# The last sum of a graph network: who issues the load of x + h, and what the small loads wait for

## The chip, the cores and the metric

The kernel runs on one core of a Trainium2 chip. The metric is device time in microseconds (us) of one execution. A core has five engines with instruction streams of their own: TensorE (PE in the profile, its weight loads PEld), VectorE (DVE), ScalarE (ACT), GpSimd (POOL) and SyncE (SP). Each has a sequencer, which handles registers, waits and the issue of DMAs (SPq, ACTq, POOLq in the rows); 16 DMA engines move the data between HBM and the core's memory.

## The reference

A graph of 50,000 nodes with 128 features and 50,000 edges (`src`, `dst`, sorted by `dst`). Two normalised blocks stand one behind the other:

```
h = relu(layernorm(x));  x = x + gnn(h, edges, edge_attr)     # two layers of messages, over both directions of every edge
h = relu(layernorm(x));  x = x + (h + segment_sum(h[src], dst))
```

The change touches only the second line: for each node, x + h plus the sum of h over the sources of its edges.

## The kernel before

The program runs six phases one behind the other: tables and index work (`setup_phase`), encoders of nodes and edges (`dense_phase`), two message layers (`flow_phase`), the second normalisation (`norm_phase`, which writes h to `h_tab` and x + h to `xh_tab` in HBM), and the last sum (`last_phase`, lines 1300 to 1453). Only `last_phase` is changed.

The last sum goes through the edges in 560 steps, called spans here: a chunk of up to 128 edge records that belong to one block of 128 nodes. 8 spans make a turn, and 70 turns run in a loop on every engine (the first is written out). For span j of turn k:

- SP (lines 1325 to 1349) reads a word of the table `stab` into a register (line 1339; one word serves two spans), waits until the buffer `meta[:, j]` is free (line 1344) and issues the small load of the 128 edge records, 16 bytes each, into `sp_meta` (line 1345, 2 KB).
- POOL (line 1359) issues an indirect load: for each of the 128 edges the row `h_tab[src]`, 512 bytes, into `sp_nbr`.
- DVE makes a matrix of zeros and ones out of the edges' places in the block (`sp_oh`, line 1372).
- PE multiplies twice into one of four PSUM banks: x + h of the block, `sp_xh`, by the identity matrix (line 1420), and the one-hot matrix by the gathered rows (line 1421). The semaphore `summed` then goes up by one; it starts at 8.
- DVE adds the bank to the running sum of the block, `sp_acc` (line 1384); the semaphore `added` goes up by one.
- ACT (lines 1427 to 1443) reads a word of the table `sdst` (line 1434, one for two spans), waits for `added` (1439) and for the store of four spans earlier (1440), and stores the block, 64 KB, to `out` (line 1441; the last 16 blocks go to a side buffer). ACT does nothing else in this phase.

x + h comes in turns: `load_own(k)` (lines 1328 to 1333) reads the first block of turn k from the table `sblock`, waits until the previous such load has landed, and loads 8 blocks, 512 KB, into a quarter of the ring `sp_xh`, which holds four turns. SP issues `load_own(k + 1)` in turn k, behind its second small load. Of the other buffers there are 8 each (`sp_meta`, `sp_nbr`, `sp_oh`, `sp_acc`), so that SP in turn k works for spans that PE reaches about a turn later. DVE's sum waits, beside its bank, until the store of 8 spans earlier has landed (line 1380).

No planner orders this phase: each engine's stream is as the code has it, and the semaphores alone tie the streams together.

Of the kernel before, what the change touches and what calls it, by code (L numbers as in the profile page):

```python
# [11 lines left out]
P = 128  # L12
# [5 lines left out]
NS = 2 * NB  # L18
# [15 lines left out]
SL = 8  # L34
# [1265 lines left out]
def last_phase(nc, g, he, h_tab, xh_tab, side, out):  # L1300
    with ExitStack() as ctx:
        q = Pools(nc, ctx)
        meta = q.sb("sp_meta", [P, SL, 4])
        xh = q.sb("sp_xh", [P, 2 * HELD, P])
# [7 lines left out]
        marked, summed, added = q.sem("span_marked"), q.sem("span_summed"), q.sem("span_added")  # L1312
        xh_in = q.sem("xh_in")
# [6 lines left out]
        def all_turns(eng, body):  # L1320
            turns = eng.value_load(g["turns2"][0:1, 1:2], min_val=2, max_val=SPANS // SL)
            body(0, True)
            with eng.Fori(1, turns) as k:  # L1323
                body(k, False)

        @block.sync
        def _(sp):
            def load_own(k):
                block_at = sp.value_load(g["sblock"][0:1, bass.ds(k, 1)], min_val=0, max_val=NS)  # L1329
                sp.wait_ge(xh_in, k * 16)  # L1330
                sp.nop(nofuse=True)
                sp.dma_start(xh[:, bass.ds((k % 4) * SL, SL), :],  # L1332
                             xh_tab[bass.ds(block_at * P, SL * P), :].rearrange("(t p) f -> p t f", p=P)).then_inc(xh_in, 16)

            def body(k, first):
                if first:
                    sp.dma_start(xh[:, 0:SL, :], xh_tab[0:SL * P, :].rearrange("(t p) f -> p t f", p=P)).then_inc(xh_in, 16)
                for j in range(0, SL, 2):
                    word = sp.value_load(g["stab"][0:1, bass.ds(k * (SL // 2) + j // 2, 1)], min_val=0, max_val=TMAX * 2048 - 1)  # L1339
                    for i in range(2):  # L1340
                        chunk = nc.s_assert_within(sp.snap(word >> 11 if i else word & 2047), 0, TMAX - 1)  # L1341
                        if not first:
                            sp.wait_ge(added, k * SL + (j + i + 1 - SL))
                            sp.nop(nofuse=True)
                        sp.dma_start(meta[:, j + i, :], he_v[:, bass.ds(chunk, 1), META:META + 4].rearrange("p a f -> p (a f)")).then_inc(span_in[j + i], 16)  # L1345
                    if j == 0:
                        load_own(k + 1)

            all_turns(sp, body)

# [74 lines left out]
        @block.scalar  # L1425
        def _(act):
            for j in range(PUTS):
                act.sem_inc(put[j], 16)
            split = act.value_load(g["turns2"][0:1, 0:1], min_val=2, max_val=SPANS // SL)
            turns = act.value_load(g["turns2"][0:1, 1:2], min_val=2, max_val=SPANS // SL)  # L1430

            def body(k, first, to, rows):
                for j in range(0, SL, 2):
                    word = act.value_load(g["sdst"][0:1, bass.ds(k * (SL // 2) + j // 2, 1)], min_val=0, max_val=(1 << 20) - 1)
                    for i in range(j, j + 2):
                        at = nc.s_assert_within(act.snap(word >> 10 if i > j else word & 1023), 0, rows - 1)
                        act.wait_ge(added, k * SL + (i + 1))
                        if not first or i >= PUTS:
                            act.wait_ge(put[i % PUTS], k * (SL // PUTS * 16) + (i // PUTS + 1) * 16)
                        act.nop(nofuse=True)  # L1440
                        act.dma_start(to[bass.ds(at * P, P), :], acc[:, i, :]).then_inc(put[i % PUTS], 16)

            body(0, True, out, NS - 2)
            with act.Fori(1, split) as k:
                body(k, False, out, NS - 2)
            with act.Fori(split, turns) as k:
                body(k, False, side, SIDE + SL)
            for j in range(PUTS):
                act.wait_ge(put[j], turns * (SL // PUTS * 16) + 16)
                act.nop(nofuse=True)  # L1450
            act.dma_start(out[SPLIT * P:N, :], side[0:N - SPLIT * P, :]).then_inc(put[0], 16)
            act.wait_ge(put[0], turns * (SL // PUTS * 16) + 32)
            act.nop(nofuse=True)
# [65 lines left out]
```

## Time and profile before

| | us |
|---|---|
| median of 3 runs | 5838.76 (5829.12 to 5848.93) |
| the profiled execution | 5835.23 |
| its span, first to last instruction | 5833.4 |
| first instruction of the last sum | 4992.9 |
| last issue of the last sum (out<-side) | 5827.9 |

The last sum is thus the last 840 us of the span. The profile is one execution; times in its rows are us from the start of the span, so all rows of this phase lie at 4993 or later. An issue row of a sequencer tells when the DMA instruction started and how long the sequencer held it, not when the data landed. A timeline merges equal instructions in a row: its length then goes from the first one's start to the last one's end, waits between them included.

### The profile page before, as it was taken

How to read it: one execution, taken by the hardware profiler on the slowest of the kernel's cores; microseconds unless marked ns; L12 is line 12 of the kernel's file. 1: busy time of each engine (PE TensorE's matmuls, PEld its weight loads, DVE VectorE, ACT ScalarE, POOL GpSimd, SP SyncE). 2: the span in 40 equal slices, each digit the busy share in tenths (PEclk: the TensorE clock that was granted, in tenths of full speed). 3: DMA queues.
4: the chain of work that ended last, by engine and by line, in shares of the span. 5: the costliest groups of instructions: out<-in, count | busy, mean ns of one | idle time of the engine just before them, and what ended most of it. 6: DMA issues, size and time to landing. Idle time of an engine off the chain costs nothing. (4 is left out here: it accounts for less than half of the span.)

```text
span 5833.4 us, 148634 instructions
## 1 busy us (share of the span) xinstructions
PE 4358.3 (75%) x27793; PEld 3390.9 (58%) x27794; DVE 3436.6 (59%) x11598; ACT 2234.6 (38%) x6540; POOL 3343.1 (57%) x3447
## 2 busy tenths in 40 slices
PE   8437777678887999999999788888898200467666
PEld 2113333334444888888888788888888200355555
DVE  8925455557775666666655555555565788433333
ACT  0024344446664555555555444444444444000000
POOL 0014444446666777777777677777777100466666
PEclk9767788889998999999999999999999655555666
DMA  9963333335555888888777667776666677555555
GB/s 384 426 205 124 122 126 135 125 135 185 186 186 173 229 233 230 227 234 234 232 232 227 168 183 179 178 182 181 181 184 182 202 246 248 150 137 133 135 136 134
DMA packets 1120453, 1127.25 MB, mean 193 GB/s; under 512 B 201546, under 2 KB 994356, under 8 KB 1112074
## 3 DMA queue, kind: packets, MB, share of 16 engines
q1 hardware_dynamic: 883658, 757.42, 41.7%
q0 software_dynamic: 122112, 277.60, 18.5%
q10 hardware_dynamic: 114640, 91.77, 4.9%
q8 instruction: 13, 0.21, 0.0%
q14 instruction: 30, 0.25, 0.0%
HBM read 581.47 MB, written 545.84 MB: 193 GB/s over the span
## 5 line engine op out<-in xcount | busy, mean ns | idle before, releaser
L974 POOL DMA_INDIRECT l_nbr<-t,l_rec x2080 | 2025.1, 974 | 668.9 <-issue 577.4
L1359 POOL DMA_INDIRECT sp_nbr<-h_tab,sp_meta x560 | 530.1, 947 | 737.8 <-DMA sp_meta<-he 596.3
L823 POOL DMA_INDIRECT he<-rec_d,pos x392 | 392.9, 1002 | 952.2 <-ACT rec_s L626 858.7
L1420 PE MATMUL sp_ps<-sp_xh,ident 128*128 x1120 | 389.6, 447 | 688.0 <-DMA sp_nbr<-h_tab,sp_meta 575.4
L996 DVE TENSOR_TENSOR l_nbr<-l_nbr,l_rec 128x256 f32<-128x256 f32 x1040 | 440.3, 424 | 775.2 <-DMA l_nbr<-t,l_rec 774.3
L1060 PE MATMUL l_s_ps<-l_oh,l_msg 128*128 128x128 f32 x4160 | 663.2, 282 | 131.2 <-ACT l_msg L1116 128.0
L1420 PEld LDWEIGHTS sp_ps<-sp_xh,ident 128*128 128x128 f32 x1120 | 262.0, 290 | 795.5 <-issue 793.9
L1116 ACT ACTIVATE l_msg<-l_pre 128x256 f32<-128x256 f32 x1040 | 435.4, 419 | 708.4 <-DVE l_pre L1005 681.1
L1050 PE MATMUL l_pre_ps<-l_own,l_oht 128*128 128x128 f32 x4160 | 694.5, 290 | 4.0 <-DMA l_own<-t 4.0
L1060 PEld LDWEIGHTS l_s_ps<-l_oh,l_msg 128*128 128x128 f32 x4160 | 549.3, 192 | 175.1 <-ACT l_msg L1116 170.4
L1016 DVE SCALAR_TENSOR_TENSOR l_acc<-l_acc,pkeep,l_s_ps 128x256 f32<-128x256 f32 x1038 | 495.5, 477 | 128.9 <-PE l_s_ps L1062 95.2
L1050 PEld LDWEIGHTS l_pre_ps<-l_own,l_oht 128*128 128x128 f32 x4160 | 550.7, 193 | 4.6 <-DMA l_own<-t 4.5
L1071 PE MATMUL l_r_ps<-l_acc,fq 128*128 128x128 f32 x2080 | 463.1, 304 | 116.8 <-ACT l_res L1123 71.6
L1005 DVE TENSOR_TENSOR l_pre<-l_pre_ps,l_nbr 128x256 f32<-128x256 f32 x1040 | 437.1, 420 | 175.2 <-PE l_pre_ps L1050 165.0
L1384 DVE SCALAR_TENSOR_TENSOR sp_acc<-sp_acc,skeep,sp_ps 128x128 f32<-128x128 f32 x559 | 194.3, 348 | 478.6 <-PE sp_ps L1421 455.8
L990 DVE TENSOR_TENSOR l_oh<-iota,l_rec 128x256 f32<-128x256 f32 x1040 | 438.4, 422 | 50.4 <-DMA l_rec<-he 41.6
L823 POOL DMA_INDIRECT he<-rec_s,pos x392 | 386.4, 986 | 119.5 <-issue 117.1
L660 PE MATMUL ht_ps<-ident,h 128*128 128x128 f32 x392 | 79.0, 335 | 465.3 <-ACT h L581 465.3
L1109 ACT ACTIVATE l_oht<-l_oht_ps 128x256 f32<-128x256 bf16 x1040 | 399.3, 384 | 26.6 <-PE l_oht_ps L1040 24.2
L1073 PE MATMUL l_r_ps<-l_acc,cdiag 128*128 128x128 f32 x2080 | 403.1, 276 | 0.0
L1072 PE MATMUL l_r_ps<-l_own,f 128*128 128x128 f32 x2080 | 403.1, 276 | 0.0
L1071 PEld LDWEIGHTS l_r_ps<-l_acc,fq 128*128 128x128 f32 x2080 | 312.3, 190 | 152.1 <-issue 98.4
(248 smaller groups left out, 8816.5 us busy)
## 6 DMA issues: line engine op xcount, KB each, us to landing
l_rec<-he SPq DMA_DIRECT2D x520, 264.0 KB
he<-wide SPq DMA_DIRECT2D x65, 2080.0 KB, 49.2
l_own<-t SPq DMA_DIRECT2D x1040, 128.0 KB
t<-l_res SPq DMA_DIRECT2D x520, 192.0 KB
t<-t_sb SPq DMA_DIRECT2D x98, 768.0 KB, 8.2
sp_xh<-xh_tab SPq DMA_DIRECT2D x71, 512.0 KB
out<-sp_acc ACTq DMA_DIRECT2D x544, 64.0 KB
l_nbr<-t,l_rec POOLq DMA_INDIRECT x2080
```

The lines of the kernel that those rows point to most:

```text
L823: pool.indirect_dma_start(he[:, :], bass.IndirectOffsetOnAxis(ap=pos[s][:, to + t:to + t + 1], axis=0), rec[s][:, t, :], None).then_inc(ou ...
L974: pool.indirect_dma_start(nbr[:, c, :], None, t_in[0:NP, :].rearrange("r (a f) -> (r a) f", f=P), bass.IndirectOffsetOnAxis(ap=rec[:, c, m ...
L990: v.tensor_tensor(oh[:, 2 * j:2 * j + 2, :], g["iota1"][:, :].unsqueeze(1).broadcast_to([P, 2, SUB]), rec[:, 2 * j:2 * j + 2, key:key + 1] ...
L996: v.tensor_tensor(nbr[:, 2 * j:2 * j + 2, :], nbr[:, 2 * j:2 * j + 2, :], rec[:, 2 * j:2 * j + 2, term_at:term_at + P], ALU.add).then_inc( ...
L1005: v.tensor_tensor(pre[:, j % 2, :], pre_ps[:, j % 2, 0:2 * P], nbr[:, 2 * j:2 * j + 2, :].rearrange("p c f -> p (c f)"), ALU.add).then_inc ...
L1016: v.scalar_tensor_tensor(acc[:, j % RING, :], old, g["pkeep"][:, bass.ds(p, 1)], s_ps[:, j % 2, 0:2 * P], ALU.mult, ALU.add).then_inc(tota ...
L1050: last = nc.tensor.matmul(pre_ps[:, j % 2, i * P:i * P + P], oht[:, j % 2, i * P:i * P + P], own[:, j, 0:P], start=True, stop=True)
L1060: nc.tensor.matmul(s_ps[:, j % 2, 0:P], msg[:, j % 2, i * P:i * P + P], oh[:, 2 * j + i, :], start=i == 0, stop=i == 1)
L1071: nc.tensor.matmul(r_ps[:, 0:P], g["fq"][:, layer, :], acc[:, j % RING, 0:P], start=True, stop=False)
L1116: nc.scalar.activation(msg[:, j % 2, :], pre[:, j % 2, :], ACT.Relu).then_inc(rectified, 1)
L1359: pool.indirect_dma_start(nbr[:, j, :], None, h_tab[:, :], bass.IndirectOffsetOnAxis(ap=meta[:, j, 3:4].bitcast(I32), axis=0)).then_inc(nb ...
L1420: nc.tensor.matmul(bank(j), g["ident"][:, :], xh[:, bass.ds(slot, 1), :].rearrange("p a f -> p (a f)"), start=True, stop=False)
```

## The change

1. `load_own` leaves SP and goes to ACT, line for line: the same table word, the same wait for the previous load, the same 512 KB. ACT issues `load_own(1)` before its loop and `load_own(k + 2)` at the head of turn k, ahead of the turn's first store. The first load, of turn 0, stays on SP. In all 72 loads are issued in place of 71.
2. SP's small load for span j of turn k waited for `added` of span j of turn k - 1, the sum on DVE. It now waits for `summed` of that same span, the end of PE's second product, which DVE's sum itself waits for.

```diff
         @block.sync
         def _(sp):
-            def load_own(k):
-                block_at = sp.value_load(g["sblock"][0:1, bass.ds(k, 1)], min_val=0, max_val=NS)
-                sp.wait_ge(xh_in, k * 16)
-                sp.nop(nofuse=True)
-                sp.dma_start(xh[:, bass.ds((k % 4) * SL, SL), :],
-                             xh_tab[bass.ds(block_at * P, SL * P), :].rearrange("(t p) f -> p t f", p=P)).then_inc(xh_in, 16)
-
             def body(k, first):
...
                         if not first:
-                            sp.wait_ge(added, k * SL + (j + i + 1 - SL))
+                            sp.wait_ge(summed, k * SL + (j + i + 1))
                             sp.nop(nofuse=True)
                         sp.dma_start(meta[:, j + i, :], he_v[:, bass.ds(chunk, 1), META:META + 4].rearrange("p a f -> p (a f)")).then_inc(span_in[j + i], 16)
-                    if j == 0:
-                        load_own(k + 1)
...
+            def load_own(k):
+                block_at = act.value_load(g["sblock"][0:1, bass.ds(k, 1)], min_val=0, max_val=NS)
+                act.wait_ge(xh_in, k * 16)
+                act.nop(nofuse=True)
+                act.dma_start(xh[:, bass.ds((k % 4) * SL, SL), :],
+                              xh_tab[bass.ds(block_at * P, SL * P), :].rearrange("(t p) f -> p t f", p=P)).then_inc(xh_in, 16)
+
             def body(k, first, to, rows):
+                load_own(k + 2)
                 for j in range(0, SL, 2):
...
+            load_own(1)
             body(0, True, out, NS - 2)
```

How the streams stand. On SP, in the loop of the last sum, the second small load of a turn and what follows it, before (`sp_xh` is x + h, `sp_meta` the edge records, `stab` and `sblock` are tables):

```order
L1341 ISA x2
L1343 REGISTER_ALU
L1345 ISA [waits span_added]
L1345 DMA sp_meta<-he 128x4
L1329 ISA
L1329 TENSOR_LOAD sblock
L1329 ISA x2
L1330 REGISTER_ALU
L1332 ISA [waits xh_in]
L1332 ISA
L1332 DMA sp_xh<-xh_tab 128x8x128
L1339 ISA
```

and the same place after:

```order
L1334 ISA x2
L1336 REGISTER_ALU
L1338 ISA [waits span_summed]
L1338 DMA sp_meta<-he 128x4
L1332 ISA
L1332 TENSOR_LOAD stab
```

Seven rows, the table word and the 512 KB issue among them, are gone between two small loads, and the semaphore of the small load's wait is another. (Line numbers of the changed kernel are lower by 7 to 9.) On ACT, the head of a turn in the loop, before (`sdst` is the table of the stores):

```order
L1444 ISA
L1434 TENSOR_LOAD sdst
L1434 ISA x2
L1436 REGISTER_ALU x2
L1436 ISA
L1437 ISA
L1439 ISA [waits span_added]
L1441 ISA [waits span_put0]
L1441 DMA out<-sp_acc 128x128
```

and after:

```order
L1444 ISA
L1424 TENSOR_LOAD sblock
L1424 ISA x2
L1425 REGISTER_ALU
L1427 ISA [waits xh_in]
L1427 ISA
L1427 DMA sp_xh<-xh_tab 128x8x128
L1433 ISA
L1433 TENSOR_LOAD sdst
L1433 ISA x2
L1435 REGISTER_ALU x2
```

The seven rows stand on ACT now, ahead of the turn's first store; the rest of ACT's turn is as it was.

## Rows read from the trace of the kernel before

**Rows 1.** The page: busy time of each engine, and the DMA slices.

```profile
PE 4358.3 (75%) x27793; PEld 3390.9 (58%) x27794; DVE 3436.6 (59%) x11598; ACT 2234.6 (38%) x6540; POOL 3343.1 (57%) x3447
DMA  9963333335555888888777667776666677555555
```

**Rows 2.** A stretch: length; busy PE, PEld, DVE, ACT, POOL; clock, DMA share, GB/s.

```profile
5090.00:5800.00 710.00, 492.14 (x1931) 399.53 (x1929) 281.84 (x966) 0.00 (x0) 457.14 (x483) 0.61 0.55 135
```

**Rows 3.** Groups of instructions, 5090 to 5833: count, busy us and mean ns, idle before.

```profile
L1359 POOL DMA_INDIRECT sp_nbr<-h_tab,sp_meta x498 | 471.5, 947 | 261.1 <-DMA sp_meta<-he 133.9 <-issue 100.8 <-PE sp_ps L1421 26.4
L1384 DVE SCALAR_TENSOR_TENSOR sp_acc<-sp_acc,skeep,sp_ps 128x128 f32<-128x128 f32 x501 | 174.1, 348 | 427.5 <-PE sp_ps L1421 407.0 <-issue 13.5 <-DMA out<-sp_acc 4.8
L1372 DVE TENSOR_SCALAR sp_oh<-iota,sp_meta 128x128 f32<-128x128 f32 x498 | 153.9, 309 | 17.1 <-issue 15.5 <-DMA sp_meta<-he 1.3 <-PE sp_ps L1421 0.3
```

**Rows 4.** Source lines of SP: count, ns min/median/max, first and last start.

```profile
L1332 SPq DMA_DIRECT2D sp_xh<-xh_tab x70: 403/404/410, 4996.9 to 5808.9; - x70
L1345 SPq DMA_DIRECT2D sp_meta<-he x560: 332/337/362, 4994.3 to 5816.3; - x187
L1323 SPq FUSED_REGOPS  x69: 59/59/70, 5004.0 to 5805.4; - x69
```

**Rows 5.** Waits of SP, 5090 to 5833: us in total, times, longest.

```profile
SPq L1344 <- DVE sp_acc L1384: 12.4, 44, 1.8
```

**Rows 6.** Timeline of SP, three windows: start, length.

```profile
5453.94 0.33 SPq L1345 DMA_DIRECT2D sp_meta<-he  x1
5455.40 0.40 SPq L1332 DMA_DIRECT2D sp_xh<-xh_tab  x1
5457.08 2.74 SPq L1345 DMA_DIRECT2D sp_meta<-he  x3
...
5457.95 1.87 SPq L1345 DMA_DIRECT2D sp_meta<-he  x2
...
5462.96 3.19 SPq L1345 DMA_DIRECT2D sp_meta<-he  x3
```

**Rows 7.** Timeline of ACT, 5455.2 to 5460.6, and 5463.2 to 5466.2.

```profile
5455.43 5.06 ACTq L1441 DMA_DIRECT2D out<-sp_acc  x5
...
5462.97 3.23 ACTq L1441 DMA_DIRECT2D out<-sp_acc  x3
```

**Rows 8.** Source lines of ACT: stores, and the loop's branch.

```profile
L1441 ACTq DMA_DIRECT2D out<-sp_acc x544: 338/346/403, 5003.2 to 5804.5; - x182
L1444 ACTq COMPARE_BRANCH  x67: 40/45/55, 5028.0 to 5804.9; - x67
```

**Rows 9.** The chain of waits, pieces of 5440 to 5500: start, us, what.

```profile
5440.48 2.62 DMA sp_nbr<-h_tab,sp_meta
...
5491.34 0.40 SPq L1332
...
5493.90 3.11 DMA sp_meta<-he
```

**Rows 10.** The chain of waits, pieces of 5464 to 5476.

```profile
5465.81 1.74 DMA sp_meta<-he
...
5467.90 4.61 DMA sp_nbr<-h_tab,sp_meta
5472.94 0.79 PE sp_ps L1420 x2
5473.73 0.44 PE sp_ps L1421 x2
...
5474.30 0.36 DVE sp_acc L1384
```

**Rows 11.** Timeline of POOL, 5450 to 5475, three gathers.

```profile
5461.65 0.95 POOL L1359 DMA_INDIRECT sp_nbr<-h_tab,sp_meta  x1 [2.20 <-DMA sp_meta<-he]
...
5465.40 0.95 POOL L1359 DMA_INDIRECT sp_nbr<-h_tab,sp_meta  x1 [0.30 <-issue]
...
5473.53 0.95 POOL L1359 DMA_INDIRECT sp_nbr<-h_tab,sp_meta  x1 [2.18 <-DMA sp_meta<-he]
```

## The prediction, made before the changed kernel ran

> **What bounds the kernel now.** The page comes first, and it tells little: no engine is above 75% over the whole span, and the DMA engines are half idle in the last slices [rows 1]. The change touches only the last sum, so I read that stage alone. Its stretches show PE busy 492 of 710 us at granted clock 0.61, DVE 282, POOL 457, DMA share 0.55 [rows 2]: no engine and no DMA engine is full there either. The period of a turn (8 spans) comes from the loads of x + h, one per turn: 70 of them, the first issued at 4996.9, the last at 5808.9, so 812.0 / 69 = 11.77 us per turn [rows 4].
>
> The next step is to ask each stream how long a turn of its own takes.
>
> - POOL: a gather holds it 0.947 us [rows 3] and stands 0.30 us behind the one before when nothing is missing [rows 11], so 8 x 1.25 = 10.0 us. It reaches 11.77 because about once a turn it waits some 2.2 us for a small load (5461.65 and 5473.53, one turn apart) [rows 11]; over 743 us that is 133.9 us [rows 3].
> - PE: 0.43 us for each of two products when packed, at the lower clock. The 0.79 in [rows 10] is a pair after a pause. Either way its 492 us of 710 leave room. DVE: 0.348 + 0.309 us per span [rows 3], 5.3 us a turn.
> - SP: it counts as busy in no column, but its sequencer has a timetable. Three small loads go from 5457.08 to 5459.82: less the last one's 0.33, one pair of spans takes 2.41 us. From the second load of a pair to the first of the next it is 1.87 - 0.34 = 1.53 us ordinarily (5457.95), and 5457.08 - 5453.94 = 3.14 us where the load of x + h stands between, so that load costs SP 1.6 us of sequencer time. The turn with the loop's branch in the middle (5462.96, 3.19 us for three) takes 2.86 for a pair, so at most 0.45 for the branch [rows 6]. Sum: 4 x 2.41 + 1.60 + 0.45 = 11.69 us against a period of 11.77.
> - The cross-check: SP's waits for `added` in 743 us (63 turns) are 12.4 us in all, 0.2 us a turn [rows 5]. SP never rests.
>
> So the stage is bound by SP's issue work, not by a wait for data. POOL's wait for the small load is what an overfull SP looks like from POOL.
>
> **The change part by part.**
>
> Removed from SP: `load_own`, seven instruction rows with their table load, 1.60 us a turn. SP's turn becomes 4 x 2.41 plus the branch. The branch lies between the 0.10 us of its measured instructions (a register operation of 0.059 and a compare of about 0.045, [rows 4, 8]) and the 0.45 above, which holds a wait; I take 0.3. That is 9.94 us. If SP were the only limit, POOL's 10.0 would be next.
>
> Added to ACT: the same instructions. ACT issues five stores in 5.06 us from 5455.43 on, when it has fallen behind and waits for nothing: less 0.34 for the last, a pair takes 2.36 us, four pairs 9.44 [rows 7]. Over the branch three stores take 3.23 us (5462.97), 2.87 less 2.36 gives at most 0.51, with a wait for DVE inside; 0.3 again. ACT's turn is now 9.74 us and it rests the remaining 2.0. The load of x + h on ACT is an operation the trace does not show. Bounds: not below its DMA issue alone, 0.40 us [rows 4]; not much above SP's 1.60. The nearest row is SP's, and ACT runs the same kind of pair 2% quicker, so I take 1.5. ACT's turn becomes 9.44 + 0.3 + 1.5 = 11.24 us. ACT is a serial stream that every span passes through: DVE may not overwrite a block's sum until the store of 8 spans earlier has landed. So after a few turns ACT falls 8 spans behind and sets the pace: **the bound moves from SP (11.7) to ACT (11.25)**.
>
> What lies behind the moved wait on ACT: `load_own(k + 2)` waits for the load one turn earlier, issued 11 us before. Loads take a few us, so in the loop this costs nothing; ahead of the loop `load_own(2)` waits for `load_own(1)`, which delays ACT's first store, now at 5003.2 [rows 8], by 0 to 2 us. I take 0.5.
>
> The transfers: 512 KB a turn are moved as before, only on ACT's queue. A small load behind the big one on SP's queue lands late: 3.11 us after its issue ended the wait before it (5493.90), with the big load issued at 5491.34 [rows 9], against 1.74 ordinarily [rows 10]. That delay of about 1.4 us goes over to the turn's first stores. The fifth store of a turn waits for the first to land. The big load is issued about 1.5 us before the first store, and a follower lands some 5.7 us after the big load's issue (5493.90 + 3.11 - 5491.34); with 64 KB to move instead of 2 KB say 6.0. The fifth store is due 1.5 + 4.72 = 6.2 us after that issue [rows 7]. So it just fits: 0, and up to 0.5 us a turn if it doesn't. Here I choose 0, since POOL's gathers and the stores no longer share the engines with the big load at the same time.
>
> The gathers stay slow while the big load moves: 4.61 us from issue to landing against 2.62 [rows 9, 10]. PE then pauses about 2 us, once a turn. With 8 buffers the round from small load to `summed` has 8 spans = 11.2 us, and its parts are 1.74, 0.3, 4.61, 0.4, 0.79, 0.44 us and SP's issue of 0.5 [rows 6, 10], together 8.8. Hidden, cost 0; the cover is 2.4 us.
>
> The other wait, `summed` in place of `added`: DVE's sum starts 0.1 us after PE's end and takes 0.36 (5474.30) [rows 10], so SP may go 0.4 to 0.9 us earlier. At present that reaches SP only in the 0.2 us per turn that it waits; afterwards SP has 1.3 us of slack a turn. 0 to -0.2 us a turn; I take 0, since ACT is late, not SP.
>
> **Sum.** (11.77 - 11.25) x 70 turns = 36.4 us, less 0.5 ahead of the loop: -36 us. The end (last stores, side buffer) is unchanged. Against the profiled execution: 5835.2 - 36 = 5799. The median of the runs shown, 5838.8, is 3.5 above it: **5803 us**.
>
> What the Trainium skill says against it: "DMA: Bandwidth & Descriptors", section "Issuing engines are not separate DMA queues", holds that DMAs from several engines interleave on the same 16 DMA engines, and that moving the issue "will only save the time on the sequencer", which is "usually small relative to the DMA itself". By that rule there is next to nothing to win. Whether "small" holds here is what the 1.60 us of SP's sequencer decides, 14% of a turn; the rule in its weight on the data side is the second rival below.
>
> The same page, section "Queues, rings and completion order", says that each DMA engine goes round the queue rows packet by packet. By it a small load on SP's row would no longer stand behind all of a 512 KB load on ACT's row, which fits the 3.11 us against 1.74 us of the rows. It doesn't change the sum, because ACT's instructions set it.
>
> **The rivals.**
>
> 1. *The bound goes down to POOL.* If ACT did the load for under 0.3 us, or the pair of stores turned out shorter than 2.36, POOL's 10.0 would set the pace, in practice about 10.3: -1.47 x 70 = -103, 5736. Against it: ACT's pair is read where it waited for nothing. A partial form (own load on ACT at 1.3 us: 11.05, -50, 5788) is possible. Chance of the full form 0.04.
> 2. *Nothing to be measured.* The period is set by the big load's burst and not by SP's instructions: the gathers at 4.61 us and the DMA engines' share remain, or ACT pays 0.3 to 0.5 us a turn for its wait on the first store. 11.55 to 11.8 a turn, -15 to +2: about 5832. For it: the fit of 6.0 into 6.2 us is tight. Against it: SP's 0.2 us of waiting. Chance 0.20.
> 3. *Slower.* ACT's queue holds the big load and the stores, one behind the other. If the first store lands later than 6.2 us after the big load's issue, the fifth store waits, ACT loses that time in every turn, and since ACT has only 0.5 us before it is slower than SP was, anything above 0.5 us a turn costs. At 1.0 us late: 12.25 a turn, +0.48 x 70 = +34, 5873. For it: DVE already waited for stores 4.8 us in 63 turns [rows 3]. Against it: that is little, and stores now land in time behind the same burst. Chance 0.08.
>
> **How the numbers follow.** The forecast (ACT at 11.1 to 11.45 a turn, 5789 to 5817) has 0.68. The time is its middle, 5803. The range reaches from the partial form of rival 1 with some margin, 5780, to the median of before in rival 2, 5840. A difference under 0.3% (17.5 us) cannot be told from no change: faster (below 5821) 0.72, from the forecast, rival 1 and a small part of rival 2; within 0.3% 0.19; slower 0.09.
>
> **What would show it.** Right: the loads of x + h stand 11.2 to 11.4 us apart on ACT; the five-store row on ACT keeps 2.36 us a pair, and ACT's stores are issued without pause all through a turn; SP has over 1 us of waits a turn, for `summed`; DVE's sum waits for stores (out<-sp_acc), tens of us in the stage instead of 4.8; POOL's wait for the small load is mostly gone and replaced by waits for PE. The spacing between the last store of a turn and the first of the next is about 3.3 us. Wrong: ACT waits for `added` or for the stores while the period is above 11.5 (rival 2 or 3), or the period falls to 10.3 with POOL's gathers back to back (rival 1).

## The result, and the profile after

The changed kernel takes 5775.37 us (median of 4 runs, 5772.53 to 5794.28), the kernel before 5837.86 (4 runs). The ratio is 0.9902, with a 95% interval of 0.9883 to 0.9921: 46 to 68 us faster, 57 in the middle. The forecast was 36 us, so the changed kernel is 28 us below the 5803 us that were forecast, and 5 us below the lower end of the stated range, 5780.

The two profiled executions say where. The last sum begins with a memset of VectorE that both have; from there to the end of the span it is 5833.4 - 4992.9 = 840.5 us before and 5775.8 - 4986.8 = 789.0 after, **51.5 us less**. The 6 us that remain lie ahead of the changed phase, where no instruction differs; over all kernels of this study, whose earlier phases are equal, the last sum began anywhere between 4975 and 5019. So below, the length of the last sum is compared, which is free of that.

The chain of work that ended last, 5090 to 5740, by line (the view cuts its list at the end), first before, then after:

```profile
by line: DMA sp_nbr<-h_tab,sp_meta 25.2%; PE sp_ps L1420 21.9%; issue 19.0%; PE sp_ps L1421 13.3%; DMA sp_meta<-he 3.9%; DVE sp_acc L1384 3.6%; SPq L1345 3.3%; POOL sp_nbr L1359 2.8%; SPq L1339 1.8%; DVE sp_oh L1372 1.6%; SPq L1341 0.8%; DV
```

```profile
by line: issue 22.7%; ACTq L1440 20.9%; ACTq L1433 12.6%; DMA out<-sp_acc 10.2%; ACTq L1435 5.1%; ACTq L1427 4.9%; ACTq L1424 4.4%; DMA sp_nbr<-h_tab,sp_meta 4.2%; PE sp_ps L1411 3.5%; PE sp_ps L1412 2.4%; DVE sp_acc L1375 1.9%; ACTq L1436 
```

Before, the chain goes mostly over the gathers and TensorE, although SP rests only 0.2 us a turn [rows 5]: it runs over the round of the buffers and not over SP's stream. That is a first sign of two limits close together, and the experiments come back to it. After, ScalarE's sequencer (ACTq), which does nothing but issue DMAs here, leads the chain. Its timeline, and the branch and first instruction of the phase from the source lines (start, length; or ns min/median/max, first and last start):

```profile
5299.81 4.96 ACTq L1440 DMA_DIRECT2D out<-sp_acc  x5
5306.24 0.43 ACTq L1427 DMA_DIRECT2D sp_xh<-xh_tab  x1
5307.85 8.05 ACTq L1440 DMA_DIRECT2D out<-sp_acc  x8
5317.28 0.41 ACTq L1427 DMA_DIRECT2D sp_xh<-xh_tab  x1
5318.88 8.12 ACTq L1440 DMA_DIRECT2D out<-sp_acc  x8
...
L1444 ACTq COMPARE_BRANCH  x67: 45/50/55, 5017.5 to 5746.5; - x67
...
L1387 DVE MEMSET sp_xh<- x1: 165/165/165, 4986.8 to 4986.8; 128x128 f32 x1
```

This is a stream without a hole: eight stores in 8.05 us, the load of x + h, eight stores. It is so in every turn from 5020 to 5750: the eight stores take 8.03 to 8.15 us. The loop's branches stand (5746.5 - 5017.5) / 66 = 11.05 us apart, against 11.77 before [rows 4]. And the waits of the other engines, 5090 to 5760 (us in total, times, longest):

```profile
DVE sp_acc L1375 <- DMA out<-sp_acc: 251.0, 114, 4.6
POOL sp_nbr L1350 <- DMA sp_meta<-he: 77.0, 85, 2.3
...
SPq L1337 <- PE sp_ps L1412: 59.7, 63, 1.8
```

VectorE waited 4.8 us for stores before [rows 3] and now 251; SP waited 12.4 us in 63 turns [rows 5] and now 59.7 us in 61, nearly 1 us a turn. The pace comes from behind, from the stores, through VectorE to everyone.

TensorE's granted clock in this stage (5090 to 5700) is 0.61 before and 0.72 after. It isn't what sets the turn: e6 below has the turn of the changed kernel at 0.64, and e10 reaches a shorter one at 0.58.

### The profile page after: what moved, and what is told of

Read it like the earlier page. It is cut to its first block and busy times, and to the rows that moved or that the text cites. A ratio compares the mean times of both kernels' runs of the same rounds, so it can differ in the third digit from the quotient of the medians.

```text
span 5775.8 us, 148712 instructions
## 1 busy us (share of the span) xinstructions
PE 4273.9 (74%) x27793; PEld 3356.4 (58%) x27794; DVE 3443.3 (60%) x11598; ACT 2240.0 (39%) x6540; POOL 3328.6 (58%) x3447
## 5 line engine op out<-in xcount | busy, mean ns | idle before, releaser
L1411 PE MATMUL sp_ps<-sp_xh,ident 128*128 x1120 | 350.1, 409 | 707.8 <-DMA sp_nbr<-h_tab,sp_meta 536.0
```

The lines of the kernel that those rows point to most:

```text
L1411: nc.tensor.matmul(bank(j), g["ident"][:, :], xh[:, bass.ds(slot, 1), :].rearrange("p a f -> p (a f)"), start=True, stop=False)
```

## The experiments

Two theories stand against each other. **Issue theory:** the sequencer that issues sets the pace, SP before, ScalarE after; what counts are its instructions. **Queue theory:** the small loads were late because they stood behind 512 KB on SP's queue, and the round over 8 buffers did the rest; what counts is which queue the large transfer is on. The change does both at once. Every kernel below was run 4 to 10 times beside the kernel before. The times of the last sum and the turns are each from one profiled execution. The turn is read from the first and last load of x + h on SP (69 turns apart) or from the first and last branch of ScalarE's loop (66 apart).

| kernel | last sum, us | turn, us | ratio of runs, 95% interval |
|---|---|---|---|
| before | 840.5 | 11.77 | 1 |
| after | 789.0 | 11.05 | 0.9902 (0.9883 to 0.9921) |
| e1 load on ScalarE, `added` | 788.8 | 11.05 | 0.9921 (0.9895 to 0.9946) |
| e2 load on SP, `summed` | 827.3 | 11.57 | 0.9978 (0.9963 to 0.9993) |
| e3 load on SP without its table read | 817.7 | 11.44 | 0.9968 (0.9953 to 0.9983) |
| e4 load on SP, 64 KB | 804.8 | 11.29 | 0.9958 (0.9940 to 0.9976) |
| e5 after, ScalarE longer | 832.3 | 11.67 | 1.0003 (0.9990 to 1.0015) |
| e6 after, SP longer | 790.1 | 11.05 | 0.9926 (0.9904 to 0.9949) |
| e7 after, no wait for stores on ScalarE | 770.3 | 10.77 | 0.9885 (0.9864 to 0.9906) |
| e8 after, one turn ahead | 791.8 | 11.08 | 0.9907 (0.9885 to 0.9930) |
| e9 e3 with `summed` | 792.7 | 11.08 | 0.9905 (0.9884 to 0.9925) |
| e10 e3 with 64 KB | 767.0 | 10.73 | 0.9874 (0.9856 to 0.9893) |
| e11 load on SP, no bounds checks there | 816.7 | 11.42 | 0.9967 (0.9945 to 0.9989) |
| e12 e7, no bounds checks | 735.9 | 10.29 | 0.9823 (0.9804 to 0.9842) |

### Which half of the change does it: e1 and e2

e1 is the changed kernel with one line set back:

```diff
-                            sp.wait_ge(summed, k * SL + (j + i + 1))
+                            sp.wait_ge(added, k * SL + (j + i + 1 - SL))
```

> The load of x + h moved to ScalarE two turns ahead as in the change, but the small loads still wait for `added`, the sum on VectorE. Issue theory (SP's sequencer was full, ScalarE's sets the pace now): all of the gain, a turn of 11.0 to 11.1 us and 5776 to 5785 us; SP has about 1 us of rest a turn, which covers the later semaphore. Rival (the earlier semaphore carries a good part of the gain): 5800 or more, a turn of 11.3 or more.

e2 is the kernel before with the opposite edit alone.

> Only the semaphore is changed: SP keeps the load of x + h, the small loads wait for `summed`. Issue theory: SP has no time to use the earlier semaphore but the 0.2 us a turn that it waited, so 0 to -14 us, a turn of 11.55 to 11.77. Rival (the round over 8 buffers is the bound, shortened by 0.5 to 0.9 us): -35 us or more, a turn of 11.3 or less.

e1 has the whole gain, 788.8 us against 789.0. e2 has 13 us of it, and in its SP row the wait is all but gone (SP's own waits, 5090 to 5740):

```profile
SPq L1344 <- PE sp_ps L1421: 2.9, 5, 1.5
```

The two halves don't add up: the earlier semaphore takes away SP's 0.2 us of rest a turn, and once the load is gone from SP there is no use for it. Both came out as the issue theory has them.

### Instructions or transfer, while the load is on SP: e3, e4, e9, e10, e11

e3 keeps the transfer on SP's queue and drops the table read ahead of it (x + h of wrong blocks is loaded):

```diff
-                block_at = sp.value_load(g["sblock"][0:1, bass.ds(k, 1)], min_val=0, max_val=NS)
...
-                             xh_tab[bass.ds(block_at * P, SL * P), :].rearrange("(t p) f -> p t f", p=P)).then_inc(xh_in, 16)
+                             xh_tab[bass.ds(k * P, SL * P), :].rearrange("(t p) f -> p t f", p=P)).then_inc(xh_in, 16)
```

> The kernel before, with the load of x + h on SP as before and as large as before, but without reading its first block from the table: the load begins at block k (so that x + h of wrong blocks comes in; the transfer is of the same size). SP loses about 0.6 us of instructions a turn (the table load 0.27, two register operations of 0.15 and the gaps), the queue is the same. Issue theory: a turn of 11.1 to 11.2 us, -40 to -45 us, about 5795. Queue theory (the small loads are late because they stand behind 512 KB on SP's queue): nothing, 5830 to 5840, a turn of 11.7.

e4 keeps the instructions and shrinks the transfer (SP also waits once, in the first turn, for the longer memset of 2.7 us):

```diff
-                sp.dma_start(xh[:, bass.ds((k % 4) * SL, SL), :],
-                             xh_tab[bass.ds(block_at * P, SL * P), :].rearrange("(t p) f -> p t f", p=P)).then_inc(xh_in, 16)
+                sp.dma_start(xh[:, bass.ds((k % 4) * SL, 1), :],
+                             xh_tab[bass.ds(block_at * P, P), :].rearrange("(t p) f -> p t f", p=P)).then_inc(xh_in, 16)
...
-            v.memset(xh[:, HELD, :], 0.0)
+            v.memset(xh[:, SL:HELD + 1, :], 0.0).then_inc(cleared, 1)
```

> The kernel before, with the load of x + h on SP by the same instructions, but one block (64 KB) of the eight is loaded; the rest of x + h is left at zero. Issue theory: SP's instructions are the same, so a turn stays at 11.5 to 11.77 us (the 0.2 us of waiting may go), 0 to -14 us. Queue theory and a theory of contention between the transfers: the small loads behind it land 1.2 us earlier and the gathers 2 us, so a turn falls to 10.3 to 11.1, -45 us or more.

Neither came out as forecast. e3 fell to 11.44 where the issue theory had 11.1 to 11.2 and the queue theory 11.7; e4 fell to 11.29 where the issue theory had at least 11.5. For e3 SP's waits tell the rest (5090 to 5750):

```profile
SPq L1343 <- DVE sp_acc L1383: 30.6, 54, 2.2
```

SP's own time, the turn less its waits, falls from 11.57 to 10.91 us, and SP now waits 0.53 us a turn for `added`. There was a second limit a little below the first. For e4 two source lines differ from before, the table read of the small loads and the issue of the load (ns min/median/max); first before, then e4:

```profile
L1339 SPq TENSOR_LOAD <-stab x280: 263/295/428, 4993.4 to 5814.3; - x140
```

```profile
L1340 SPq TENSOR_LOAD <-stab x280: 262/269/437, 4998.6 to 5786.5; - x140
L1333 SPq DMA_DIRECT2D sp_xh<-xh_tab x70: 347/348/356, 5002.3 to 5781.3; - x70
```

The same instructions take less time without the large transfer: 0.056 us at the issue and 0.026 at the median of each of the four table reads, some 0.16 us a turn. That is a part of the 0.48 us; SP showed no wait at all in e4, so the 0.2 us of waiting are another. The remaining 0.1 was not taken apart. The large transfer was lengthening SP's stream as well as the round.

The next three take the second limit apart.

> The kernel before with the load of x + h on SP at its full size but without its table read (wrong blocks are loaded), and the small loads waiting for `summed`. With `added` this stream took 10.85 us of instructions in a turn of 11.46 (e3). If the round over the 8 buffers, stretched by small loads that stand behind 512 KB, held it there, the earlier semaphore gives up to 0.4 us a turn: 11.0 to 11.1, stage of 790 to 797 us. If only the transfer on SP's queue held it, and not the round: 11.4 still, stage about 815.

> The kernel before with the load of x + h on SP without its table read and of one block only (64 KB, the rest of x + h is zero), the small loads waiting for `added`. SP's instructions take about 10.6 us. If the 512 KB in front of the small loads held e3 at 11.46, a turn falls to SP's own time, 10.6 to 10.7, stage about 765. If the wait for `added` holds it whatever the transfer's size: 11.3 or more, stage of 810.

e11 is the kernel before, complete, with SP's table words taken without bounds checks at run time, which makes SP's stream some 2.5 us a turn shorter (the edit is that of e12 below). The trace has 61 instruction rows a turn on SP in place of 87, over six fewer a pair of spans, where the expectation says about three.

> The kernel before, complete, the load of x + h on SP, but SP's table words are used without the bounds checks at run time, which takes about three register instructions out of each pair of spans: SP's turn falls from 11.5 to about 9 us. Pure issue theory: GpSimd's 10.0 us becomes the bound, 10.1 to 10.3 a turn, stage of 735 to 745 us. Theory that the queue is a second limit close behind (small loads behind 512 KB, the round over 8 buffers): 11.2 to 11.4 a turn, stage of 805 to 815.

e11 is the clearest: SP has 2.3 us a turn to spare, its own time is 9.1 us, and the turn is still 11.42, the same as e3's. Its waits, 5090 to 5740:

```profile
SPq L1349 <- DVE sp_acc L1389: 132.8, 146, 2.7
```

So with the 512 KB load in SP's stream and the wait for `added`, the round over the 8 buffers is a floor at 11.4 us, whatever SP's own time. e9 shows the same floor from the other side: with `summed` it sinks to 11.08 or below, where SP's stream takes over again. And e10 shows that the size of the transfer makes it: with 64 KB in place of 512 the turn is 10.73, SP never waits and goes its own time.

The letter of the queue theory, that the small loads are late because they stand behind the 512 KB on the same queue, is another matter. The traces hold the landings of each small load. For those issued 1 to 2 us after the load of x + h the median time from issue to landing is (5090 to 5700):

| kernel | load of x + h | small loads | median, us |
|---|---|---|---|
| before | 512 KB, SP | 52 | 3.6 |
| e11 | 512 KB, SP | 104 | 3.6 |
| after | 512 KB, ScalarE | 48 | 3.5 |
| e1 | 512 KB, ScalarE | 54 | 3.6 |
| e4 | 64 KB, SP | 54 | 1.8 |
| e10 | 64 KB, SP | 57 | 1.8 |

A small load on SP's queue is as late with the 512 KB on ScalarE's queue as behind them on its own. e12 (below) has it on the critical chain, a small load issued by SP 1.5 us after the load of x + h on ScalarE (a row of ScalarE's timeline, then one of the chain, where the length goes to the landing):

```profile
5456.88 0.41 ACTq L1430 DMA_DIRECT2D sp_xh<-xh_tab  x1
...
5458.42 3.45 DMA sp_meta<-he
```

So it is the transfer in flight that slows the small loads, not the queue that they share with it. What ends with the move is that the load stands in SP's stream: it held back the small loads behind it by its own instructions and put them always right behind the big transfer. e1 has 512 KB, `added`, the same late small loads and yet a turn of 11.05 with 1.2 us of rest for SP, so the floor of 11.4 is gone or lower. Which of the two, the held-back issue or the fixed place, made the floor was not taken apart.

What this says of the change: SP's instructions were the first limit (11.57 us without waits), the round with the big load in SP's stream was the second (11.4); the kernel before, at 11.77, stood 0.2 above the first, the two meeting now and then. Taking only instructions off SP won 23 to 24 us (e3, e11). The change had to get below both, and moving the load out of SP's stream does (e1).

### Who sets the pace after: e5, e6, e8

e5 and e6 add one unused table read a turn, on ScalarE and on SP:

```diff
+                act.value_load(g["sblock"][0:1, bass.ds(k, 1)], min_val=0, max_val=NS)
```

> The changed kernel with one more table read a turn on ScalarE, whose value is not used: four instructions, 0.6 us of ScalarE's sequencer. Theory that ScalarE's stream sets the pace now: a turn of 11.6 us instead of 11.04, +35 to +45 us against the changed kernel, about 5815. Rival (another stream or the round over the buffers sets it): within 10 us of the changed kernel's 5775.

> The changed kernel with the same unused table read a turn on SP instead. SP's turn of 9.83 us becomes 10.45, still below ScalarE's 11.04, so by the theory that ScalarE sets the pace nothing is lost: 5770 to 5782. Rival (SP is still the bound, or the small loads are needed as early as possible): +35 us or more, 5810.

e5 costs 43.3 us of the last sum, 0.62 a turn, one for one; e6 costs 1.1. (By the medians of the runs e5 lies 58 us above the changed kernel, 5833.2 against 5775.4, and e6 8; the profiled execution of e5 is the fastest of its ten, and the rest of the difference isn't explained.) ScalarE's sequencer is the bound of the changed kernel, shown by the branches of its loop in e5, 770.3 / 66 = 11.67 us apart, and in e6, 729.3 / 66 = 11.05:

```profile
L1445 ACTq COMPARE_BRANCH  x67: 45/50/55, 5014.1 to 5784.4; - x67
```

```profile
L1446 ACTq COMPARE_BRANCH  x67: 45/50/55, 5022.7 to 5752.0; - x67
```

e8 loads x + h one turn ahead, `load_own(k + 1)` in turn k.

> The changed kernel with the load of x + h one turn ahead on ScalarE instead of two. Issue theory: ScalarE runs up to 8 spans behind TensorE, so the load for turn k + 1 is issued when TensorE is close to needing it and lands some 4 us later; TensorE then starts each turn about 4.5 us after ScalarE's head of the turn, which still leaves ScalarE 6 us of lead, so a turn stays near 11.1 us and the time within 10 us of 5775, with a new wait of TensorE for x + h. Rival (the distance of two turns is needed): TensorE's pause reaches ScalarE, 11.5 us or more a turn, 5805 or more.

Measured: 791.8 us, 2.8 more, and a wait that is large and costs next to nothing, because TensorE's lead on ScalarE covers it (5090 to 5740):

```profile
PE sp_ps L1411 <- DMA sp_xh<-xh_tab: 215.3, 55, 5.0
DVE sp_acc L1375 <- DMA out<-sp_acc: 5.0, 9, 1.1
```

VectorE's 247 us of waiting for stores (the changed kernel in the same stretch) became TensorE's 215 us for x + h. The same slack is spent elsewhere. That the load goes two turns ahead isn't what the gain comes from.

### A shorter stream on ScalarE: e7 and e12

e7 lets ScalarE issue a store without waiting for the one of four spans earlier; two neighbours share a semaphore and VectorE waits for both of the turn before.

```diff
-                if not first:
-                    dve.wait_ge(put[j % PUTS], k * (SL // PUTS * 16) + j // PUTS * 16)
+                if not first and j % 2 == 0:
+                    dve.wait_ge(put[j // 2], k * 32)
...
-                        if not first or i >= PUTS:
-                            act.wait_ge(put[i % PUTS], k * (SL // PUTS * 16) + (i // PUTS + 1) * 16)
...
-                        act.dma_start(to[bass.ds(at * P, P), :], acc[:, i, :]).then_inc(put[i % PUTS], 16)
+                        act.dma_start(to[bass.ds(at * P, P), :], acc[:, i, :]).then_inc(put[i // 2], 16)
```

> The changed kernel with shorter work on ScalarE: it no longer waits for the store of four spans earlier before it issues one (8 waits a turn with their register work, 0.6 to 0.8 us); two neighbouring stores share a semaphore, and VectorE's sum waits for both of the turn before. Theory that ScalarE sets the pace: a turn of 10.3 to 10.4 us, -45 to -50 us against the changed kernel, about 5728; GpSimd's 10.0 us is the next bound. Rival (the stores or the memory traffic set it, so that the wait only moves to VectorE): no gain, 5770 or more.

The direction is right and the size is not: 0.27 us a turn, not 0.6 to 0.8. The stream still has no hole; the eight stores of a turn take 7.84 us against 8.05, so a wait less, with its register work, is only 0.03 us of sequencer time:

```profile
5400.11 7.84 ACTq L1436 DMA_DIRECT2D out<-sp_acc  x8
```

e12 takes, on top of e7, the bounds checks from the table words and the block numbers of SP and ScalarE:

```diff
+        why = "the tables of setup_phase hold values in these bounds"
+
+        def load_word(eng, at, top):
+            return nc.s_assert_within(eng.value_load(at), 0, top, skip_runtime_bounds_check_because=why)
...
-                    word = act.value_load(g["sdst"][0:1, bass.ds(k * (SL // 2) + j // 2, 1)], min_val=0, max_val=(1 << 20) - 1)
+                    word = load_word(act, g["sdst"][0:1, bass.ds(k * (SL // 2) + j // 2, 1)], (1 << 20) - 1)
...
-                        at = nc.s_assert_within(act.snap(word >> 10 if i > j else word & 1023), 0, rows - 1)
+                        at = nc.s_assert_within(act.snap(word >> 10 if i > j else word & 1023), 0, rows - 1, skip_runtime_bounds_check_because=why)
```

> The changed kernel, complete, with ScalarE not waiting for stores (as in e7) and both SP and ScalarE without bounds checks on table words. ScalarE's turn falls from 10.7 to about 8 us, SP's from 9.8 to about 8, so GpSimd's 8 x 1.25 = 10.0 us sets the pace if nothing else does: 10.1 to 10.4 a turn, stage of 735 to 750 us, ratio to before about 0.983. Rival (the round over the buffers, with gathers slowed by the 512 KB transfer, stops it earlier): 10.6 or more, no better than e7's 770 us.

It takes 5729.28 us (4 runs), ratio 0.9823, and its last sum 735.9 us: 105 us off the kernel before, twice what the change won. The turn is 10.29 us; GpSimd's gathers stand back to back but for one short wait:

```profile
5406.19 0.94 POOL L1355 DMA_INDIRECT sp_nbr<-h_tab,sp_meta  x1 [0.30 <-issue]
...
5408.69 0.94 POOL L1355 DMA_INDIRECT sp_nbr<-h_tab,sp_meta  x1 [0.30 <-issue]
5410.04 0.95 POOL L1355 DMA_INDIRECT sp_nbr<-h_tab,sp_meta  x1 [0.41 <-DMA sp_meta<-he]
```

That is GpSimd's 8 x 1.25 = 10.0 us plus some 0.3. Its price is that a wrong table would no longer be stopped. How its gain over e7 is shared between SP's checks and ScalarE's wasn't tried.

## Why the prediction was right, and where its sizes were off

The direction and the step that carries it, the bound going from SP's sequencer to ScalarE's, were right. The size was not: 51.5 us of the stage where 36 were forecast, with a turn of 11.05 us, just below the stated 11.1 to 11.45.

- **What bounds the kernel.** Right in its main step: SP's sequencer at 11.57 us a turn (11.69 in the prediction's sum) in a period of 11.77. That the bound moves to ScalarE was the forecast's centre, and e5, e6 and the hole-free stream show it. But "not by a wait for data" left out how close the round over the buffers was: its floor of 11.4 (e3, e11) stood below by less than 0.2 us, and a fix of SP's instructions alone would have been overpriced.
- **ScalarE's turn.** Forecast 11.24, measured 11.05: 0.19 x 70 = 13 us, most of the difference between the 36 forecast and the 51.5 of the stage. The term that was mis-sized is the pair of stores, 2.36 us from the five-store row [rows 7]. After, five stores take 4.96 us and eight take 8.05; with 0.83 us between the two of a pair (5447.29 and 5448.11 in the chain after) and 0.34 for the last issue, a pair is 2.29 to 2.31. The other term came out: from the eighth store's start (5315.56) to the next turn's first (5318.88) are 3.32 us where some 3.3 were forecast, so the branch and the load together take 1.86 us against 1.8. Then 4 x 2.29 + 1.86 = 11.02. The five-store row of before [rows 7] held two unequal pairs, 2.39 us from 5455.43 and 2.33 from 5457.82, and the two issues that open them took 0.39 and 0.38 us in place of 0.346 at the median [rows 8], right after SP issued the 512 KB (5455.40) [rows 6]. The shortest pairs of before take 2.31 (the shortest tenth, 5090 to 5700). So some 0.05 of the 0.07 us is one slow stretch taken for all; a pair should have been read from more than one place. The register line behind each first store has 0.093 in place of 0.100 us after; why the same instructions differ wasn't tested.
- **The first store of a turn in time for the fifth.** Priced at 0, and 0 it is: the stream on ScalarE has no hole. The fit isn't tight either: the turn's first store lands 3.6 us after its issue at the median (4.1 at most), where the prediction's 6.0 less 1.5 gives 4.5, and the fifth is issued 4.6 us after it.
- **The wait for `summed`.** Priced at 0 inside the change, and up to 0.2 us a turn on the side of SP; e1 against the changed kernel gives 0 us, e2 alone 13.
- **The big load's effect on the small ones.** This step was wrong. The forecast had the small load's delay go over to the stores, stores and gathers no longer sharing the engines with the big load, and POOL's wait "mostly gone". The small loads are as late as before while the 512 KB move, 3.5 us, only from ScalarE's queue, and so are the stores (3.6) and the gathers (4.59 at 5438.51 in the chain after). POOL's wait is smaller, not gone: 77.0 us in 670 against 133.9 in 743 [rows 3], one wait a turn of 1.4 us where it had been 2.2. It costs nothing because it is covered, and that ScalarE sets the pace is why the wrong step did no harm to the number.
- **Rival 1** (GpSimd's 10.0 sets the pace) was right not to be expected of this change: ScalarE forbids it. e12 shows that it is the next floor. Its partial form had the measured turn, 11.05, but by a load of 1.3 us on ScalarE; what was shorter is the pair, and the load with the branch took 1.86. **Rival 2** named the mechanism of the second limit, but for the kernel after, where it doesn't bind; it binds with the load on SP. **Rival 3** did not come about.
- **The rule on issuing engines** ("DMA: Bandwidth & Descriptors", "Issuing engines are not separate DMA queues", in the Trainium skill) holds in its letter: what was saved first is sequencer time. Its "usually small" doesn't hold here: 1.6 us of a turn of 11.8. On the data side the traces bear it out: which engine issued the 512 KB makes no difference to how late the small loads land (3.6 and 3.5 us).
- **The small load no longer behind all of the big one.** The prediction expected this once the two stand on different queues, outside its sum. The runs show no gain from it: the small loads land 3.5 us after their issue all the same.
- **Slips in its sums.** Three stores over the branch give 3.23 - 0.34 = 2.89 us, not 2.87, and 11.1 us a turn gives 5792, not 5789; neither moves the forecast by more than 2 us.

Between the 51.5 us of the stage and the 57 us of the runs lies the start of the phase, which differs from execution to execution in either direction; nothing of it is put down to the change.

## What to carry to other kernels

A sequencer that only issues DMAs shows as busy in no column; add up its timetable for one turn (issue rows, table reads, the branch) and compare it with the period before believing any wait. Work moved to an idle engine's queue makes that engine the next candidate: add up its turn as well, from several stretches, and look for the next floor below both, since the gain ends there. Where small loads feed the critical round, keep a large load out of the stream that issues them; another queue alone did not make them land sooner here. And ask what a register instruction is there for, since the bounds checks of SP alone took about 2.5 us of its turn (e11), more than the 1.6 us of the load that was moved.

## What the runs showed of the hardware

- A table read by a sequencer takes 0.26 us at least, but 0.38 at the median where it follows the branch ahead of the load of x + h on ScalarE (277/379/470 ns), and up to 0.48 elsewhere; what makes it long wasn't isolated.
- The issue of 512 KB holds the sequencer 0.40 to 0.41 us, that of 64 KB or 2 KB 0.33 to 0.35. The size of the transfer is thus a small part of its issue; the register work around it is the large one.
- A further wait ahead of a DMA costs its engine, with its register work, 0.03 us when the semaphore is already there (e7), much less than had been expected.
- While 512 KB are in flight, small loads of 2 KB issued 1 to 2 us after them land after 3.5 to 3.6 us instead of 1.8, whether the 512 KB were issued by SP (before, e11) or by ScalarE (after, e1).
- The run-time bounds checks on table words took 2.5 us of SP's turn, 26 of its 87 instruction rows (e11).
